# Convolution and attention on one core: the last layer's results in contiguous columns, the transposes reading every fourth

### What does this kernel compute?

```python
def _switch(x, W1, ln_b, W2, b2, rs):
    B, L, U = x.shape
    h = x.reshape(B, L // 4, 4 * U)
    f = jnp.einsum('blu,uv->blv', h, W1)
    f = f - jnp.mean(f, axis=1, keepdims=True) + ln_b
    f = f * jax.lax.rsqrt(jnp.mean(f * f, axis=1, keepdims=True) + LN_EPS)
    g = jax.nn.gelu(f, approximate=True)
    s = jnp.einsum('blv,vu->blu', g, W2) + b2
    out = jax.nn.sigmoid(rs) * h + s * CAND_W
    return out.reshape(B, L, U)
...
x = _L0_conv_ref(x, ...)
t = _to_tokens(x)
t = t + _L1_attn_ref(_ln_t(t), L1_attn_Wqkv, ...)
t = t + _L1_ffn_ref(_ln_t(t), L1_ffn_W1, ...)
```

### What does the change do?

A pair's 1024 columns were laid out after the last layer as (b c g l): each group's results went to four runs of 128 columns, and the addition's innermost index moved 512 columns at a step. Now they are laid out as (g l c b): a group's results fill 512 columns in order, and a transpose of the attention part reads 128 columns at a distance of four. As a group's new columns overlap columns from which the other group's inputs are read, the first group's addition waits until the second group's keep_a and keep_b are done (kept at 2n + 4, not 2n + 2).

```diff
             else:
 
                 cut = lambda t: t.rearrange("p (l c b) -> p l c b", c=2, b=2)
-                to = lambda new, x: x[:, bass.ds(st.pair(ahead), 1), :].rearrange("p a (b c g l) -> p (a g) l c b", b=2, c=2, g=2)[:, k]
+                to = lambda new, x: x[:, bass.ds(st.pair(ahead), 1), :].rearrange("p a (g l c b) -> p (a g) l c b", b=2, c=2, g=2)[:, k]
             return cut, to
...
             dve.wait_ge(S["sb_done"], n + 1)
-            dve.wait_ge(S["kept"], 2 * n + 2)
+            if st.seg(ahead).way_out == LAST and st.slot(ahead) == 0:
+
+                dve.wait_ge(S["kept"], 2 * n + 4)
+            else:
+                dve.wait_ge(S["kept"], 2 * n + 2)
...
     def sample(x, s):
 
-        return x[:, s // 4, :].rearrange("p (b c g l) -> p b g c l", b=2, c=2, g=2)[:, s % 2, s // 2 % 2]
+        return x[:, s // 4, :].rearrange("p (g l c b) -> p b g c l", b=2, c=2, g=2)[:, s % 2, s // 2 % 2]
```

### Where does the old version spend its time?

One profiled execution on the slowest core, in us unless ns is written; L12 is line 12 of the kernel. 1 busy time (PEld: TensorE's weight loads), 2 busy tenths in 40 slices (PEclk: granted clock), 3 DMA queues, 4 the chain that ended last, 5 costly groups with the idle time before them and its releaser, 6 DMA issues. The chain is left out here.

```text
span 1193.8 us, 18662 instructions
## 1 busy us (share of the span) xinstructions
PE 1167.3 (98%) x5853; PEld 922.2 (77%) x5853; DVE 1006.7 (84%) x2106; ACT 930.4 (78%) x1878; POOL 925.5 (78%) x920
## 2 busy tenths in 40 slices
PE   8999999999999999999999999999999999999995
PEld 7788888788888877888787878888878877676663
DVE  3799999888888888888888888888888888868785
ACT  3788888888788878888887888788878887648775
POOL 5777877787777777777877777787789998658783
PEclk9999999999999999999999999999999999999898
DMA  8344444444444444202444454444444442001111
GB/s 191 110 106 107 114 125 107 117 121 114 106 107 119 119 110 121 62 1 54 111 126 109 108 129 109 106 107 121 119 111 122 113 106 54 1 1 25 25 28 35
DMA packets 88415, 112.61 MB, mean 94 GB/s; under 512 B 25579, under 2 KB 75132, under 8 KB 88316
## 3 DMA queue, kind: packets, MB, share of 16 engines
q1 hardware_dynamic: 84876, 106.47, 35.3%
q0 software_dynamic: 1264, 4.15, 1.2%
q10 hardware_dynamic: 2176, 0.79, 0.4%
HBM read 57.89 MB, written 53.48 MB: 93 GB/s over the span
## 5 line engine op out<-in xcount | busy, mean ns | idle before, releaser
L335 ACT ACTIVATE hidden<-hidden,shift,scale 128x256 f32<-128x256 f32 x864 | 431.3, 539 | 169.4 <-DVE shift L472 169.4
L528 POOL TENSOR_TENSOR scale<-power,half_power 128x6 f32<-128x6 f32 x144 | 191.2, 1328 | 148.6 <-DVE power L463 148.6
L478 DVE TENSOR_TENSOR g_l<-hidden,g_h 128x512 fp32r<-128x512 f32 x432 | 294.7, 682 | 3.1 <-ACT g_h L345 3.1
L457 DVE BATCH_NORM_STATS2 stats<-hidden 128x6 f32<-128x512 f32 x432 | 284.5, 686 | 0.7 <-PE hidden L616 0.7
L345 ACT CAST g_h<-hidden 128x512 fp32r<-128x512 f32 x432 | 253.8, 588 | 22.1 <-ACT hidden L335 0.7
L535 POOL TENSOR_TENSOR xb_hl<-xb,xb_hl 64x512 fp32r<-64x512 f32 (+1 forms) x168 | 190.7, 1141 | 53.8 <-DVE shift L472 45.3
L542 POOL TENSOR_TENSOR xa_l<-xa,xa_h 128x512 fp32r<-128x512 f32 (+1 forms) x168 | 193.7, 1159 | 11.3
L628 PE MATMUL switched<-g_h,w2a_h 128*128 128x512 f32 x432 | 173.2, 401 | 4.7 <-ACT g_h L345 3.2
L637 PE MATMUL switched<-g_l,w2b 128*128 128x512 f32 x432 | 172.1, 398 | 0.5
L635 PE MATMUL switched<-g_h,w2b 128*128 128x512 f32 x432 | 171.4, 397 | 0.0
L629 PE MATMUL switched<-g_h,w2a_l 128*128 128x512 f32 x432 | 171.2, 396 | 0.0
(11 more groups left out here) (138 smaller groups left out, 1839.2 us busy)
## 6 DMA issues: line engine op xcount, KB each, us to landing
swap<-new_a SPq DMA_DIRECT2D x64, 512.0 KB, 2.8
xa<-swap SPq DMA_DIRECT2D x128, 192.0 KB, 3.2
swap<-new_b SPq DMA_DIRECT2D x64, 256.0 KB, 3.5
xb<-swap SPq DMA_DIRECT2D x64, 192.0 KB, 4.0
xa<-swap SPq DMA_DIRECT2D x64, 128.0 KB, 3.6
xb<-swap SPq DMA_DIRECT2D x64, 64.0 KB, 3.7
out_dram<-o SPq DMA_DIRECT2D x32, 96.0 KB, 2.3
tok<-in_x_dram SPq DMA_DIRECT2D x24, 96.0 KB, 4.7
```

The costliest lines, as they stand in the source:

```text
L335: nc.scalar.activation(hidden[:, k, t, :].rearrange("p (l b) -> p b l", b=2)[:, b], hidden[:, k, t, :].rearrange("p (l b) -> p b l", b=2)[ ...
L457: nc.vector.bn_stats(stats[:, k, t, :, :].rearrange("p b s -> p (b s)"), hidden[:, k, t, :]).then_inc(S["stat"], 1)
L478: nc.vector.tensor_tensor(g_l[:, k, t, :], hidden[:, k, t, :], g_h[:, k, t, :].bitcast(F32), ALU.subtract).then_inc(S["gl"], 1)
L528: nc.gpsimd.tensor_tensor(scale[:, st.slot(), :], power[:, st.slot(), :], half_power[:, :], ALU.pow).then_inc(S["rstd"], 1)
```

### How long did it take before?

| | before |
|---|---|
| time, median of 3 runs | 1194.4 us (1193.95 to 1198.03) |
| the profiled execution: its time, its span | 1195.58 us, 1193.8 us |
| PE busy | 1167.3 us, 98% |
| DVE busy | 1006.7 us, 84% |
| ACT busy | 930.4 us, 78% |
| POOL busy | 925.5 us, 78% |
| 983 to 1035 us, a stretch of 52.0 us in the last layer: PE, DVE, POOL busy | 51.25, 45.92, 42.35 us |

### Faster or slower?

Slower: a run takes 1.7% more time than it did.

| | before | after |
|---|---|---|
| time, median | 1195.9 us (1193.95 to 1198.03) | 1217.4 us (1216.12 to 1217.97) |
| the profiled execution's span | 1193.8 us | 1213.9 us |
| PE busy, mean granted clock | 98%, 0.99 | 97%, 0.977 |
| DVE, POOL busy | 1006.7, 925.5 us | 999.9, 921.6 us |

The change made the kernel slower: ratio 1.0172, 95% interval 1.0154 to 1.0191, or 21.5 us. VectorE and POOL were busy for a little less time than before; what grew is waiting and PE's time for the same work (1167.3 to 1179.5 us busy). (The median of before lies between 1194.4 and 1196.7 us, from group to group of runs; an experiment is compared with the group that ran beside it.)

A forecast was written before the change was run, and what follows sets the result against it. VectorE was taken to pace the last eight convolution steps; +5.3, +3.7 for each of two pairs, about +0.7, less 0.8 twice gave about +11.8 us: 1206 us, 8 times in 10 between 1200 and 1211.

The forecast's parts named there:

- wait for keep: Group 0's part_b on VectorE waits until group 1's keep on POOL is done: 5.3 us, on the path.
- loop of the wait: After the first wait, a pair of last-layer steps loops over VectorE and POOL: 19.0 us against 15.2 before.
- first pair: First pair of last-layer steps: its part_b waits for the keep ending at 997.86 us, +5.3 us.
- first step of the loop: The first step of a pair on VectorE, taken as 6.8 us of the 19.0 us loop.
- last pair: Last pair of last-layer steps: about +0.7 us, as no low halves are left on POOL, some 3 us less.
- drain: The last two results, where PE waits for the writes: shorter writes save 0.8 us twice.
- two more pairs: The two pairs after the first, each a loop of 19.0 us against 15.2: +3.7 us each.
- mostly under the matmuls: 0 to 2 us: Attention transposes: a stride may lengthen the 64 loads of xa from 138 ns, mostly hidden: 0 to 2 us.
- 4.6 + 1.5 us: Rival: keeps come early, the wait is hidden, only shorter writes count: 1188 us; faster by over 0.5% given 0.05.

### Why was the prediction wrong?

The prediction said: slower, because the first group's addition must wait for the second group's keep (the scaled residual inputs that POOL computes), and this wait is on the path; 1206 us, 1200 to 1211. The kernel took 1217.4 us. The direction and the main cause were right; of the 21.5 us that came, the sum held 11.8.

**The main cause: the wait for keep.** There are three waits of 5.3 us and one of 2.4 us on VectorE, with PE idle behind them (3.33 us at the first). That condition alone, put into the kernel before, cost 18.3 us (1214.35 us). With contiguous writes added to it the kernel took 1211.7 us, 2.6 us less, and with the reads at a distance of four 1217.4 us, 5.7 us more: that is the change. With the wait made needless, by columns of their own for the first groups, the changed kernel fell to 1203.4 us. So the wait is worth 14 to 18 us, by what else is in the kernel.

**The loop of the wait was priced nearly rightly.** The prediction put 5.3 us on the first pair and a loop of 19.0 us on each later one, where 5.30 and 19.19 us were measured. Its 6.8 us for the first step of the loop stands in no row of the kernel before (a step with contiguous writes took 6.96 us there); 6.87 us were measured. The loop goes over POOL, which does keep last, and the length of the writes is in it too: with the same wait and scattered writes a pair took 20.48 us.

**The failed step, first part: the last pair (from the third wait to the last) and the drain (from the last wait to the last write) were summed at full clock.** From step 135, the last one ahead of the change, to the last write the time grew by 15.0 us, not 11.8. Term by term, in us against the kernel before:

| term | predicted | the change | the change, PE kept busy in the waits |
|---|---|---|---|
| first pair | +5.3 | +5.3 | +5.3 |
| two more pairs | +7.4 | +7.9 | +7.9 |
| last pair | +0.7 | +1.8 | +1.05 |
| drain | -1.6 | 0.0 | -2.4 |
| sum | +11.8 | +15.0 | +11.8 |

Behind the idle stretches PE ran partly at 1.2 GHz: the granted clock was 0.66 in the 10 us from 1052 us on and a matmul took 0.63 us instead of 0.40 us, so that the last second products ate what the shorter writes gained in the drain. With PE given repeated work in the waits, the clock stayed at 1.00 and the same stretch grew by 11.8 us. So 3.2 us go with the idle time and its clock, all in the last two terms. That the sum then equals the forecast's figure is in part luck, as the errors of three terms cancel (+0.5, +0.35 and -0.8 us). The whole kernel did not get faster by the repeated work (1217.6 us): in the profiled execution, the slowest of four, the part behind the convolution became 6.6 us longer.

**The failed step, second part: the reads, "mostly under the matmuls: 0 to 2 us".** They cost 6 to 10 us. With contiguous reads put back into the changed kernel, it took 1211.7 us, 5.7 us less; with distant reads alone put into the kernel before, 1205.3 us, 8.6 us more than its 1196.7 us beside it; without the wait, the kernel with contiguous writes took 1193.6 us with contiguous reads and 1203.4 us with distant ones. A first share is the loads, which went from 138 to 196 ns and are not hidden: at full clock a turn (one sample of the attention part) took 7.49 us where it took 7.27 us before, 0.22 us for four loads longer by 58 ns each, or 3.5 us over 16 samples. The transposes of xa in one turn start 0.58 us apart (1067.60 and 1068.18 us) where they started 0.46 us apart before (1052.19 and 1052.65 us): the two longer loads between them show in full.

The other share is the clock. The part behind the convolution grew by 7.25 us, with three turns of over 10 us at a clock of about 0.67 instead of one. That distant reads come with more slow turns is shown by four profiles with them (3 to 5 slow turns) against four without (one each). The mean granted clock of the single executions points the same way: without the wait, its median was 0.976 in both kernels with distant reads (five executions each, 0.972 to 0.986), and with contiguous reads 0.984 with contiguous writes and 0.987 in the kernel before (ten and fourteen executions, 0.981 to 0.990). Why the reads do it is open: the clock fell while PE was busy in the whole of the stretch, and no run here changed that alone.

On the loads, the Trainium skill's page "SBUF — State Buffer", in the section "Door 1: The DMA port swizzle (why `[64,N]` ≈ `[32,N]`)", states that each access that crosses to a new 16-byte line of SBUF pays a penalty. Every fourth fp32 column is in a new line each time. The trace agrees: 196 against 138 ns. No run here tried another distance, so that the line is the reason is not shown.

**The gain was real but small.** The contiguous writes took 0.69 us instead of 1.09 us and the step fell from 7.61 to 6.96 us where no wait stood in the way. Alone, with columns of their own for the first groups and contiguous reads, they made the kernel 0.3% faster (1193.6 us, ratio 0.9971, 0.9951 to 0.9991). That is less than the 4.6 + 1.5 us that the prediction gave them: the last layer became 4.7 us shorter, 4.0 in its steps and 0.8 in the drain, and the part behind it 1.7 us longer.

### What carries over to other kernels?

A layout that puts one group's results over another group's inputs buys its shorter writes with an order between groups. Before taking it, read from the trace when the last reader of the overwritten columns ends: here it was the last job in POOL's list, 5.3 us after the writer was ready. A saving of 0.4 us on a write that happens 16 times does not pay for a wait of 5.3 us that happens three times and one of 2.4 us, and the order that the transposes then read has a price of its own, here 6 to 10 us.

When a wait is priced, look also at what PE does in it: here the idle time was followed by work at the lower clock (0.63 us for a matmul instead of 0.40 us), and where PE was then waited for, this came on top of the wait.

### What was not expected of the hardware?

- A weight load of 128 fp32 columns took 138 ns with columns side by side and 196 ns at a distance of four, and one of 64 rows 134 and 193 ns. The load is longer by 58 or 59 ns whether it has 128 or 64 rows.
- The granted clock fell to 0.67 in stretches where PE counted as busy for 10.00 of 10.00 us, not only behind idle time. In the kernel kept busy through its waits it stayed at 1.00 through the convolution and then, in the execution profiled, fell for longer (0.67 from 1100 to 1130 us) than in the change itself. A total gain from keeping PE busy did not show.
- Times with distant reads and no wait scattered, over 1195.9 to 1207.6 us with contiguous writes and 1202.7 to 1211.8 us with scattered ones, while the changed kernel with its wait stayed within 1216.1 to 1218.0 us. With contiguous writes the time went with the mean granted clock of the execution: 1195.9 us at 0.986, 1198.7 at 0.984, 1203.4 and 1203.9 at 0.976, 1207.6 at 0.972.
